# Another order of the products at the batch borders of an attention and expert kernel, and in its last batch

**Profile.** One profiled execution on the slowest core, in us unless ns is written; L12 is line 12 of the kernel. 1 busy time (PEld: TensorE's weight loads), 2 busy tenths in 40 slices (PEclk: granted clock), 3 DMA queues, 4 the chain that ended last, 5 costly groups with the idle time before them and its releaser, 6 DMA issues.

```text
span 1219.9 us, 58424 instructions
## 1 busy us (share of the span) xinstructions
PE 1140.4 (93%) x24428; PEld 1022.9 (84%) x24429; DVE 890.1 (73%) x2511; ACT 714.5 (59%) x1700; POOL 321.9 (26%) x459
## 2 busy tenths in 40 slices
PE   6899999999999999999999999998978999999990
PEld 5688888878887888888788888887878999999990
DVE  6889788877987897788788878877883444444445
ACT  5677466746665674667466656656644555555550
POOL 4000111111111111111111111131572555555551
PEclk9999999999999999999999999999998999999995
DMA  7000000000000000000000000002235777777788
GB/s 249 1 4 7 12 13 13 15 12 12 15 12 12 15 15 13 12 13 15 12 15 12 15 12 13 17 23 62 71 114 201 264 273 270 262 264 266 272 299 331
DMA packets 58759, 107.56 MB, mean 88 GB/s; under 512 B 8944, under 2 KB 29552, under 8 KB 58544
## 3 DMA queue, kind: packets, MB, share of 16 engines
q1 hardware_dynamic: 48096, 81.09, 19.1%
q0 software_dynamic: 9152, 19.06, 4.8%
q10 hardware_dynamic: 1296, 4.19, 0.8%
HBM read 28.67 MB, written 24.45 MB: 44 GB/s over the span
## 4 chain that ended last, share of the span: by engine, by line
PE 79%; DVE 11%; issue 3%; DMA 3%; POOL 3%; ACT 1%; SPq 0%; DVEq 0%; POOLq 0%; ACTq 0%
PE bank L1283 12%; PE bank L1285 10%; PE bank L1284 10%; PE bank L1457 8%; PE bank L1569 8%; PE bank L1435 5%; PE bank L1383 5%; PE bank L1420 4%; PE bank L1322 4%; PE bank L1409 4%; PE bank L1446 2%; PE bank L1369 2%; DVE qs L871 2%; PE bank L1401 2%; POOL sorted_tokens L570 1%
## 5 line engine op out<-in xcount | busy, mean ns | idle before, releaser
L1240 DVE TENSOR_TENSOR aT<-bank,aT 128x256 f32<-128x256 f32 (+1 forms) x213 | 90.1, 423 | 145.0 <-ACT aT L786 139.7
L515 POOL COPY xn<-meta 128x2 f32<-128x2 f32 x128 | 25.3, 198 | 638.4 <-PE bank L1420 376.2
L615 POOL DMA_INDIRECT expert_rows<-yt,wdi x142 | 137.3, 967 | 141.4 <-ACT yt L792 118.8
L1283 PE MATMUL bank<-xTh,Wh 128*128 128x256 f32 x512 | 152.0, 297 | 0.6 <-DVE xs L865 0.6
L653 ACT ACTIVATE sq<-ks 128x512 f32<-128x512 f32 x128 | 78.6, 631 | 122.8 <-DVE ks L871 113.6
L677 ACT ACTIVATE qs<-qs,cvec 128x128 f32<-128x128 f32 x480 | 145.9, 392 | 0.2 <-DVE cvec L920 0.2
L1284 PE MATMUL bank<-xTh,Wl 128*128 128x256 f32 x512 | 145.2, 284 | 0.0
L1285 PE MATMUL bank<-xTl,Wh 128*128 128x256 f32 x512 | 145.1, 283 | 0.0
L519 POOL DMA_INDIRECT sorted_tokens<-xn,slot x128 | 125.9, 984 | 51.7 <-POOL xn L515 49.3
L1283 PEld LDWEIGHTS bank<-xTh,Wh 128*128 128x128 f32 x512 | 98.2, 192 | 47.5 <-issue 39.4
L653 ACT ACTIVATE sq<-qs 128x512 f32<-128x512 f32 x128 | 78.9, 630 | 97.5 <-DVE qs L871 87.9
(11 more groups left out here) (216 smaller groups left out, 2644.7 us busy)
## 6 DMA issues: line engine op xcount, KB each, us to landing
cw<-guh SPq DMA_DIRECT2D x71, 352.0 KB
cw<-gul SPq DMA_DIRECT2D x71, 352.0 KB
xt<-sorted_tokens SPq DMA_DIRECT2D x71, 132.0 KB, 2.2
er<-expert_rows SPq DMA_DIRECT2D x15, 512.0 KB, 6.9
xa<-in_x SPq DMA_DIRECT2D x8, 512.0 KB, 11.5
out<-xa ACTq DMA_DIRECT2D x7, 512.0 KB, 5.9
gu<-in_gate_up_w SPq DMA_DIRECT2D x8, 352.0 KB, 3.4
expert_rows<-yt,wdi POOLq DMA_INDIRECT x142, 2.4
```

What stands on the lines that cost most here:

```text
L615: pool.indirect_dma_start(ys_d, bass.IndirectOffsetOnAxis(ap=wdi[:, q:q + 1], axis=0), yt[:, q, :], None).then_inc(f_sc[q], 16)
L1240: last = dve.tensor_tensor(a_, bank[1 + FT * s + t][0:k, W:2 * W], a_, ALU.mult)
L1283: pe.matmul(dst, ah, bh, start=start, stop=False)
```

**Old kernel.**

| what | value |
|---|---|
| median of 3 runs | 1228.57 us (1228.19 to 1231.27) |
| profiled execution, its time and span | 1221.66 us, span 1219.9 us |
| TensorE matmul busy | 1140.4 us, 93% of the span |
| VectorE, ScalarE busy | 890.1 us (73%), 714.5 us (59%) |
| GpSimd busy | 321.9 us (26%) |
| chain that ended last | TensorE 79%, VectorE 11%, issue 3%, DMA 3%, GpSimd 3%, ScalarE 1% |
| mean granted TensorE clock | 0.985 of full speed |

**Reference program.**

```python
xn = _layernorm(x)                       # x: (8, 1024, 128)
q, k, v = heads(Wq), heads(Wk), heads(Wv)    # heads(W): xn @ W.T, 16 heads of 64
qn = max over tokens of norm(q); kn = max over tokens of norm(k)
q, k = q / qn, k / kn
kv   = cumsum(k[..., :, None] * v[..., None, :], axis=tokens)
num  = cumsum(v, axis=tokens) + einsum('bhnd,bhnde->bhne', q, kv)
den  = arange(1, n + 1) + einsum('bhnd,bhnd->bhn', q, cumsum(k, axis=tokens))
attn = (num / den) @ Wo.T + bo
w, idx = top_k(softmax(xn @ router_w), 2)    # w divided by its sum
ffn  = sum over the two chosen e of w_e * ((silu(xn @ gate_e) * (xn @ up_e)) @ down_e)
out  = x + attn + ffn
```

**Change tried.** At the seven batch borders four things move. `outer` and `keys` of TensorE go ahead of `spread`. The output product of the batch's last block goes from after the next block's scores to before them. The three operations of `values_rest` on VectorE go from block 6 of the batch to the border, between finding the scale and using it. ScalarE copies the keys out before it scales the first queries.

In the last batch, from its second block on, the output product of the block before stands between the product with the past state and the results; before, it stood behind the results and the next values. VectorE's `attended` goes ahead of `heads` there. `heads_from` is cut in two functions, `past` and `results`, with the same matmuls. Two of GpSimd's waits on TensorE's progress in the last batch are renamed to fit, and the order of the PSUM banks follows the new order.

```diff
@@ TensorE, the loop over blocks g
-                if c == 0 and g > 0:
+                past(g)
+                if c > 0 and not more:
                     project(g - 1)
-                heads_from(g)
+                results(g)
                 if c == CB - 1 and more:
                     norms(G, 0)
...
                     norms(G, 1)
                     project(g - 1)
                     turn(g)
-                    spread(b + 1)
                     outer(g + 1)
                     keys(g + 2)
+                    spread(b + 1)
+                    project(g)
                     scores(g + 1)
                     continue
...
-                if c > 0:
+                if c > 0 and more:
                     project(g - 1)
@@ VectorE
-                if c == 0 and g > 0:
+                if c > 0 and not more:
                     attended(g - 1)
                 heads(g)
...
                     scale_of(b + 1)
                     attended(g - 1)
+                    values_rest(b + 1)
                     scale_out(b + 1)
                     state(g + 1)
+                    attended(g)
                     mask(g + 1)
                     continue
...
-                if c > 0:
+                if c > 0 and more:
                     attended(g - 1)
...
-                if c == 6 and more:
-                    values_rest(b + 1)
@@ ScalarE
                     heads_out(g)
+                    keys_out(g + 2)
                     scale_q(b + 1, 0)
-                    keys_out(g + 2)
@@ PSUM order at the border (and the same moves as above elsewhere)
                     yield from uses_T(g)
-                    yield ("C", b + 1)
                     yield from uses_D(g + 1)
                     yield from uses_KT(g + 2)
+                    yield ("C", b + 1)
+                    yield ("O", g)
                     yield from uses_S(g + 1)
@@ GpSimd, within(step, n)
                 if n == 1:
+                    pool.wait_ge(a_N, 2 * step + 2)
+                if n == 2:
                     pool.wait_ge(a_V, min(2 * (step + 2) + 2, 2 * C))
-                if n == 2:
-                    pool.wait_ge(a_O, step)
```

More of the change, by code:

```diff
@@ L297, in psum_order @@
                 G, more = NCP * (b + 1) + c // 2, b < B - 1
-                if c == 0 and g > 0:
+                yield from uses_N(g)
+                if c > 0 and not more:
                     yield ("O", g - 1)
-                yield from uses_N(g)
                 if c == CB - 1 and more:
@@ L1385, in scores, with at_, past @@
                 last.then_inc(a_S, 1)
-            def heads_from(g):
+            def at_(g, hg, par, t, i):
+                return pbank("N", g, hg, par)[halves(t ^ par), V1 * i:V1 * i + V1]
+            def past(g):
                 b, c = g // CB, g % CB
-                def at_(hg, par, t, i):
-                    return pbank("N", g, hg, par)[halves(t ^ par), V1 * i:V1 * i + V1]
                 for hg in range(2):
@@ L1408, in heads_from, with results @@
                                 j, w = tokens(g, t)
-                                last = pe.matmul(at_(hg, par, t, i), qs[halves(par), j, 4 * hg + i, w],
+                                last = pe.matmul(at_(g, hg, par, t, i), qs[halves(par), j, 4 * hg + i, w],
                                                  st[halves(par), (2 * c + t) % 4, 4 * hg + i, :], start=False, stop=False)
                     last.then_inc(a_I, 1)
+            def results(g):
                 pe.wait_ge(e_A, 2 * g + 2)
@@ L1419, in heads_from @@
                                 r = halves(t)
-                                last = pe.matmul(at_(hg, par, t, i), A[r, g % 2, par, 4 * hg + i, :], vaug[r, g % 2, par, 4 * hg + i, :],
+                                last = pe.matmul(at_(g, hg, par, t, i), A[r, g % 2, par, 4 * hg + i, :], vaug[r, g % 2, par, 4 * hg + i, :],
                                                  start=False, stop=(i == 3))
```

**After the run.** Change in run time: +0.44%.

The changed kernel takes 1235.47 us in the median of 6 runs against 1228.54 us before (6 runs). The ratio is 1.0044, with a 95% interval of 1.0025 to 1.0063: some 5.4 us slower (0.0044 x 1228.5), at least 3.1 us by the interval. One run with a granted clock of 0.839 (1297.92 us) is left out of the ratio. The forecast was 1228.0 us with a range up to 1230.8 us.

What follows compares the result with a forecast made beforehand. TensorE was taken to bound the attention stage, with only its waits movable. The sum was 1228.6 - 2.7 (scale) - 2 (squares) + 3.8 (scores and masking) + 0.3, about 1228.0 us, range 1224.3 to 1230.8.

Steps and rivals of the forecast that it cites:

- moves work inside that slack: Last batch: the new order fits within TensorE's 2.9 us wait for the first expert tile; routing delayed by up to 0.5 us.
- The wait for the scale: Seven borders: TensorE's 2.7 us wait before the small spreading product goes, with 1.8 us of work now in front.
- the wait for squares: Borders, ahead of the norms: 5.3 us shrinks by 0.2 to 0.4 us at up to six borders, some 2 us.
- the scores wait: Borders: first scores wait for key copies, four scalings and freed banks, about 0.15 us past the output product's end.
- the masking: Borders: the output product no longer hides the 1.29 us masking, so the results wait about 0.4 us.
- the prediction's border terms: Seven borders: 2.7 us and some 2 us of waits won, some 3.8 us lost to scores and masking.
- The named way to slower: Borders: past values delay the scale on VectorE, scores and masking wait 0.6 us more each, 1233 us; slower had chance 0.10.

**Why the prediction was wrong.**

The change made the kernel 0.44% slower, 5.4 us by the ratio, where no change within the noise was forecast (1228.0 us). Two causes were found. The larger is the order in the last batch: alone, with the old borders, it made the kernel take 1.0039 [1.0022, 1.0056] times as long, 4.8 us; taken as what the change costs beyond the 2.3 us of its borders it is 3.1 us (5.4 - 2.3). The smaller is the new border, 2.3 us alone (1.0019 [1.0000, 1.0038]) and 3.1 us when the last two blocks of the change were put back (1.0025 [1.0012, 1.0038]).

**The last batch: the step that failed was "moves work inside that slack", at most 0.5 us.** The prediction saw that TensorE waited 2.9 us for the first expert tile and took this as room for whatever moved there; what it priced was a delay of the routing on VectorE. It did not ask what the output product had hidden where it stood. Behind the results its 2 us gave VectorE time for the division, some 3.1 us, that the turned results need. In the middle of the batch the next values, the state update and the scores give that time as well, and with the new order in blocks 57 to 61 alone the kernel took 1.0002 [0.9987, 1.0017] times as long. In the last two blocks there are no values and no scores any more. There TensorE's wait for the division rose from 2.7 to 5.0 us in all. The turned results of these two blocks before, and then after:

```profile
905.72 0.71 PE L1446 MATMUL bank<-ident,num 64*128 64x64 f32 x16 [0.56 <-DVE num L945]
...
912.95 0.71 PE L1446 MATMUL bank<-ident,num 64*128 64x64 f32 x16 [2.13 <-DVE num L945]
```

```profile
915.20 0.71 PE L1448 MATMUL bank<-ident,num 64*128 64x64 f32 x16 [2.03 <-DVE num L946]
...
924.02 1.12 PE L1448 MATMUL bank<-ident,num 64*128 64x64 f32 x16 [2.99 <-DVE num L946]
```

The two steps between turned results grew from 15.2 us (897.72 to 912.95) to 19.2 us (904.83 to 924.02). GpSimd's scatters, through which the prediction saw the last batch's chain run, left the chain that ended last; it now runs through this division. With only these two blocks in the new order the kernel took 2.1 us longer (1.0017 [1.0004, 1.0030]), and with these two put back in the changed kernel 3.1 us of its 5.4 us were left, though the intervals of the two overlap.

**The slack was not as free as it looked.** The queue that loads the first expert tile first waits for the last results. With the new order in the last two blocks alone, the results ended at 920.6 us, the weights' issue began at 920.7 us and the tile's load at 922.3 us. Putting the output product ahead of the last results therefore moved the far end of the slack as well. With the whole change half a microsecond of wait for the tile was left of 2.9 us.

**Half of the last batch's 4.8 us is not split cleanly.** The last two blocks alone (2.1 us) and the inner blocks alone (0.2 us) add up to less than both together, though the intervals overlap. The traces offer a reason: the inner order has a longer stall ahead of the results of block 62 (1.53 to 2.84 us in four traces, against 0.69 to 1.52 us in four with the old order), and with the old last blocks the slack takes it up (1.68 us of wait for the tile left), while the new last blocks have used the slack already. This is a reading of single traces.

**A part of the last batch's loss shows in the clock.** In the trace of the last batch alone TensorE waited 2.98 us for the last division, and 0.3 us after it went on, at 930.3 us, the granted clock fell to the lower of its two levels (1.2 GHz) for 13.7 us; in the seven other traces it lay there for 6.8 to 10.2 us in all at the change to the experts. From the first expert tile to the end that trace takes 306.2 us, against 303.4 us before and 304.0 us with the change. Among all runs of the last batch alone and of the kernel before on that chip, those with a mean granted clock of 0.982 or 0.983 differ by 2.9 us in the median (1236.8 against 1233.9 us) where all of them differ by 4.8 us. Whether the longer waits bring the lower clock was not tested.

**The borders: the waits came about much as said, and the sum missed all the same.** The wait for the scale (2.7 us) went; the wait for squares fell by 1.7 us where about 2 us was said; the scores wait 1.5 us in seven borders, where 0.15 us each was said; the masking 1.9 us, where 0.4 us each was said. These add up to -1.0 us (-2.7 - 1.7 + 1.5 + 1.9), close to the -0.9 us of the prediction's border terms. At the fifth border, where no trace with all of the old or all of the new border has another stall, the two steps from the turned results of the batch's last block but one to those of the next batch's first take 29.8 us with the new border (three traces) and 29.9 us with the old one (four traces): there gain and loss cancel, much as forecast.

Over the whole kernel, though, the new borders cost 2 to 3 us. The step that failed is the unspoken one that all other time on TensorE stays as it is. At the sixth and seventh border the new order has one more stop inside the results, 0.35 to 0.65 us that the profile names "issue", where the old one has none, and the same two steps take 0.3 to 1.2 us longer. The next step, from a batch's first block to its second, takes 12.81 us behind the fifth and sixth border in all five traces with the spreading product in its old place, and 14.0 to 14.3 us in five of six such steps with the new border, although TensorE's instructions between the two are the same, in the same order. Most of the extra time is again a stall inside the run of short products that the profile names "issue" (0.95 us at 746.70 with the change, none there before). Behind the first three borders this step takes 13.7 to 15.1 us in every trace, with such a stall in both orders, so the tie to the order rests on the later borders. With the output product alone moved ahead of the scores, the step stayed at 12.81 us and the time within its noise (1.0011 [0.9994, 1.0028]); which of the other moves brings the stalls, and how, was not separated.

**The named way to slower did not happen.** It was a late scale, 0.6 us at each border, through the past values on VectorE. The scores waited 0.22 us, and the spreading product no longer waited for the scale. (Seven times 0.6 us on 1228.0 us would have been 1232.2 us, not the 1233 us that the prediction gave.)

**What to carry to other kernels.**

Before a product is moved, list what it hides where it stands: a filler behind one wait is worth most where no other filler is left, so the last blocks of a loop, which have no next block's work, are to be summed by themselves. Slack in front of a transfer is only slack if nothing on the path that starts the transfer moves with the work; read the code of the issuing queue for the semaphores it waits on. And a single pair of traces can differ by several us ahead of the place that changed; a variant that leaves that stretch untouched tells what the difference there is worth.

**What was not expected of the hardware.**

TensorE stops inside runs of short products although it waits for no other engine: with the change 12.6 us in all in the results alone, in 18 idle times. The page lists a queue that brings only instructions (packets, MB, share of 16 engines):

```profile
q8 instruction: 178, 2.92, 1.0%
```

Its packets are of 16384 bytes (2.92 MB / 178). In the traces of the kernel before, of the change, of the borders alone and of the last batch alone, every idle time of TensorE over 0.25 us that is named "issue", between 100 and 905 us, ends 1.2 to 1.6 us after a packet of this queue has arrived: 22, 26, 28 and 25 of them. A moment taken at random lies 2.5 us after such a packet in the median, and in 8% of cases 1.2 to 1.6 us after one. The two longest stalls, 2.80 us with the last batch alone and 2.84 us with its inner blocks alone, end 1.5 and 1.4 us after one. So these stalls are read as the wait for the next instructions. They fall into the runs of short products, and they come at other places, and at other lengths, in kernels whose instructions differ in order alone.

The Trainium skill's page "Runtime: NRT & Kernel Launch", section "Instruction fetch mechanics", says that instructions come in blocks of 16 KiB and that crossing a block's end is mostly hidden. The size agrees with the packets here; the cost does not, with single stalls of up to 2.84 us, and the measurement decides.
